# ScalarE fills one more mask, and the score is turned twice: an attention and feed-forward kernel

## The diff under test

In every step that also outputs a batch (`has.o`, steps 3 to 16 of those that have a y side, 14 in all), ACT fills bank 1 of the y side as a third fill, and PE's mask matmul on that bank is gone. PE's wait for the fills counts three of them per step instead of two. The score, which took one transpose into 128 columns of bank 1, is now turned into two neighbouring blocks of 128 columns, in every step with a y side; in steps with the fill these two matmuls run without the start flag. VectorE still reads only the first block.

```diff
                     fill(sy[0], shuty_l[:, :], filledy1)
                     act.wait_ge(h2_t_ready, n - 1)
                     fill(sy[2], shuty_l[:, :], filledy1)
+                    if has.o:
+                        fill(sy[1], shuty_l[:, :], filledy1)
...
                     at_least(pe, out_ready, n - 2)
-                    pe.transpose(sy[1][:, D:D + P], score_wide[:, :], ident[:, :]).then_inc(score_in_psum, 1)
+                    for k in range(KC):
+                        ins = pe.matmul(sy[1][:, D + k * P:D + (k + 1) * P], score_wide[:, :], ident[:, :], start=not has.o, stop=True,
+                                        is_transpose=True, skip_group_check=True)
+                    ins.then_inc(score_in_psum, 1)
...
                 if has.y:
-                    add_mask(sy[1], shuty_l[:, :])
+                    if not has.o:
+                        add_mask(sy[1], shuty_l[:, :])
                     pe.wait_ge(qk_t_ready, n)
                     if has.f:
-                        pe.wait_ge(filledy1, 2 * n - 2)
+                        pe.wait_ge(filledy1, 3 * n - 4)
```

## What the kernel has to compute

```python
scores = x @ w_router
_, idx = jax.lax.top_k(scores, CAP)                 # CAP = 128: all rows, ordered
x_sel = jnp.take_along_axis(x, idx[:, :, None], axis=1)
h = rmsnorm(x_sel, g1)
q, k, v = ...                                       # from h @ W_qkv.T
att = jnp.einsum('bqhd,bkhd->bhqk', q, k) / math.sqrt(HD)
att = jnp.where(jnp.triu(ones, 1), -jnp.inf, att)
x_attn = (softmax(att) @ v) @ W_out.T
h2 = rmsnorm(x_sel + x_attn, g2)
x_ff = jax.nn.silu(h2 @ W1.T) * (h2 @ W2.T) @ W3.T
x_proc = x_sel + x_attn + x_ff
```

## The kernel as it stood

| | |
|---|---|
| median of three runs | 477.09 us (475.55 to 481.46) |
| the profiled execution | 477.16 us, span 475.4 us |
| granted clock of PE, mean | 0.996 of full speed |
| busy, share of the span | PE 90%, PEld 67%, DVE 74%, ACT 59%, POOL 38% |
| chain that ended last | PE 66%, DVE 15%, issue 10%, ACT 3%, DMA 3% |
| step of the pipeline in the steady stretch | 22.31 us (262.40 to 284.71) |

### Its profile

The page is one execution under the profiler, slowest core; times in us unless marked ns, Lnnn a source line. Parts: engine busy times, 40 slices in busy tenths (PEclk is TensorE's granted clock), DMA queues, the critical chain, the costliest instruction groups (busy, mean ns, idle before and its releaser), DMA issues.

```text
span 475.4 us, 11780 instructions
## 1 busy us (share of the span) xinstructions
PE 428.7 (90%) x4122; PEld 318.9 (67%) x4122; DVE 350.5 (74%) x1002; ACT 281.7 (59%) x594; POOL 180.6 (38%) x392
## 2 busy tenths in 40 slices
PE   0399998777799999999999999999999999999786
PEld 0144447654577778777777877878778777777665
DVE  6429770466779879797979797979788797978642
ACT  1034444636476767677677767676777676774431
POOL 4477664143434334342434333334343342320200
PEclk9999999999899999999999999999999999999999
DMA  8389945100001010101000000001010101000000
GB/s 310 112 273 382 333 167 195 34 22 14 22 14 34 15 35 12 44 2 42 22 22 22 22 22 22 22 22 33 11 33 11 44 0 44 0 13 1 13 11 12
DMA packets 16528, 29.31 MB, mean 62 GB/s; under 512 B 3054, under 2 KB 10392, under 8 KB 16248
## 3 DMA queue, kind: packets, MB, share of 16 engines
q1 hardware_dynamic: 12968, 21.51, 13.0%
q0 software_dynamic: 2384, 7.21, 5.3%
q10 hardware_dynamic: 1152, 0.28, 0.3%
HBM read 18.76 MB, written 8.13 MB: 57 GB/s over the span
## 4 chain that ended last, share of the span: by engine, by line
PE 66%; DVE 15%; issue 10%; ACT 3%; DMA 3%; POOL 2%; POOLq 0%; DVEq 0%
PE bank L782 13%; PE bank L823 12%; PE bank L832 10%; PE bank L740 9%; PE bank L761 6%; PE bank L802 4%; PE bank L810 3%; PE bank L774 2%; PE bank L728 2%; PE bank L788 2%; PE bank L795 2%; DVE mixed_blocks L1102 2%; DVE maxy_pad L1094 2%; DVE maxy_pad L1088 2%; DMA kv_raw<-kv_sorted,kv_index 1%
## 5 line engine op out<-in xcount | busy, mean ns | idle before, releaser
L622 ACT ACTIVATE bank<-shut_now 128x512 f32<-128x512 bf16 x116 | 67.9, 600 | 58.3 <-DVE maxx_pad L1088 39.5
L823 PEld LDWEIGHTS bank<-tile_ctx,w_pad 128*128 128x128 f32 x704 | 82.3, 192 | 15.3 <-issue 7.3
L823 PE MATMUL bank<-tile_ctx,w_pad 128*128 128x128 f32 x704 | 89.7, 280 | 3.1 <-DVE tile_ctx L1177 2.6
L1088 DVE TENSOR_REDUCE maxy_pad<-bank 128x4 f32<-128x512 f32 x64 | 40.7, 678 | 28.8 <-PE bank L782 28.8
L832 PE MATMUL bank<-w_pad,tile_ctx 128*128 128x256 f32 x192 | 55.3, 404 | 0.0
L1088 DVE TENSOR_REDUCE maxx_pad<-bank 128x4 f32<-128x512 f32 x64 | 40.9, 685 | 18.4 <-PE bank L782 18.4
L518 POOL TENSOR_TENSOR powy_out<-powy_in,neg_half 128x2 f32<-128x2 f32 x16 | 11.5, 719 | 99.1 <-DVE powy_in L1156 99.1
L740 PE MATMUL bank<-wkv_sb,tile_ctx_t 128*128 x92 | 44.6, 610 | 0.3 <-issue 0.3
L832 PEld LDWEIGHTS bank<-w_pad,tile_ctx 128*128 128x128 f32 x192 | 32.5, 188 | 16.0 <-issue 13.6
L622 ACT ACTIVATE bank<-shuty_t 128x512 f32<-128x512 bf16 x64 | 38.1, 598 | 7.5 <-DVE maxy_pad L1088 5.4
L617 ACT ACTIVATE probsy<-bank 128x512 f32<-128x512 f32 x64 | 33.1, 604 | 7.1 <-PE bank L795 7.1
(11 more groups left out here) (190 smaller groups left out, 903.6 us busy)
## 6 DMA issues: line engine op xcount, KB each, us to landing
wkv_sb<-in_wkv SPq DMA_DIRECT2D x1, 4096.0 KB, 13.5
kv_sorted<-probsx SPq DMA_DIRECT2D x12, 256.0 KB, 7.4
kv_sorted<-probsy SPq DMA_DIRECT2D x11, 256.0 KB, 6.8
x_all<-in_x SPq DMA_DIRECT2D x4, 512.0 KB, 9.0
qx_t<-wkv_sb SPq DMA_DIRECT2D x16, 128.0 KB, 2.0
out<-tile_ctx SPq DMA_DIRECT2D x16, 128.0 KB, 1.7
time_rows<-in_times SPq DMA_DIRECT2D x1, 1024.0 KB, 5.7
wqkv_sb<-in_wqkv_t SPq DMA_DIRECT2D x1, 768.0 KB, 10.3
```

The costliest lines, as they stand in the source:

```text
L622: act.activation(bk[:, :].rearrange("p (c m) -> p c m", c=C), mask.unsqueeze(1).to_broadcast([P, C, P]), ACT.Copy, scale=NEG).then_inc(don ...
L823: ins = pe.matmul(bk[:, j * P:(j + 1) * P], w[:, k, c * P:(c + 1) * P], h2_t[:, k, :], start=(j + k == 0), stop=(k == KC - 1), skip_group_ ...
L1088: ins = dve.tensor_reduce(pad[:, :, g, 0], side[g][:, :].rearrange("p (c m) -> p c m", c=C), AX.X, ALU.max)
```

## Timing with the edit

Run time went up by 2.0%.

The changed kernel took 487.44 us (median of 4 runs, 484.73 to 487.82) against 476.32 us for the kernel before (4 runs, 474.87 to 481.46); the ratio is 1.0202 with a 95% interval of 1.0151 to 1.0252. Repeated later against other runs of before it took 485.12 us (ratio 1.0153, 1.0107 to 1.0199). So it is slower in both; whether by more than 2% the first measurement leaves open, and the second says no. The ratios leave out the few executions that were over 1.5% longer than the fastest of their kernel (one of before took 717 us at a granted clock of 0.57), and they aren't exactly the quotient of the two medians. The profiled execution took 487.82 us, its span is 486.0 us (475.4 before).

The account below looks back on a forecast made before the run. It took TensorE to hold nearly all of the chain, with the score products waiting for ACT's fills. 0.56 + 0.14 = 0.70 us for 14 batches, 9.8 us, taken as 8: 477.1 + 8 = 485.1 us, range 479.5 to 488.5.

Parts of the forecast that it names:

- The mask matmul taken from TensorE is worth nothing: TensorE's 0.32 us mask matmul on the down projection's bank is hidden: the y side's score products wait for ACT's second fill.
- The third fill costs 0.56 us per step: Behind ACT's two fills, which took 1.12 us, a third delays the y side's score products by 0.56 us.
- The second turn costs 0.14 us per step, all of it reaching the mask: One more 128-column matmul ahead of VectorE's ranking adds 0.1 to 0.16 us, all reaching the mask and the fills.
- The exponentials of the x side come later but stay hidden: The x side's exponentials, begun at 266.70, start 0.56 us later but hide behind the later score products.
- The sum: Third fill 0.56 plus second turn 0.14 makes 0.70 us for each of 14 batches, 9.8 us.
- The discount from 9.8 to 8 us: Part of the 9.8 us may be caught up in the VectorE stretches behind, so 8 us was taken.
- The premise that nearly all of a step's chain lies on TensorE: In the steady stretch one batch takes 22.31 us, and nearly all of its chain of waits lies on TensorE.

## Afterwards

### Why the prediction was right

The main cause of the measured time is that the score products of the self-attention (the y side) can't begin before all of their bank masks are in place, and that ACT's fills already ended last among these, or level with PE's. The third fill adds 0.52 us there (1.64 us for three against 1.12 for two), in each of 14 steps, and nothing behind takes it up. With the fill alone, and the score turned once, a pair of steady steps was 1.03 us longer than before; with the second turn alone it was 0.08 us longer; with both, 1.11. A third fill of half the length made the pair 0.42 us shorter again. And the same ACT operation with nobody waiting for it made it 0.12 us longer than before: it is the wait that costs, not ACT's work.

- **The mask matmul taken from TensorE is worth nothing.** Predicted from the start of the products at the end of the second fill. Right to 0.05 us: in the kernel before, the products began 0.05 to 0.06 us after the second fill in every steady step, so without the mask matmul they could have begun only that much earlier. The prediction called the matmul hidden; it was hidden in every second step, with 0.08 us to spare, and ended level with the fill in the others. Without it and with the longer fills, PE idles 0.83 us of a step ahead of the products; by the prediction's own times it would be 266.81 + 0.56 − 266.56 = 0.81 us.
- **The third fill costs 0.56 us per step.** The cause was right, the size a little high: 0.52 us. The prediction took half of the time of two fills, but one fill alone takes 0.60 us, two 1.12 and three 1.64, so that each further one adds 0.52. The Trainium skill, "ScalarE: Activation LUTs", section "What ACT_TABLE_LOAD costs", has an activation with immediate scale and bias at 186 ns plus 0.833 ns per element, with 93 ns of overlap back to back. Worked out from it, a further fill of 512 elements is an estimated 186 + 427 − 93 = 520 ns. The trace agrees: 1.64 − 1.12 = 0.52 us.
- **The second turn costs 0.14 us per step, all of it reaching the mask.** This term was mis-sized. The ranking did start 0.11 us later, but only 0.04 us per step arrived (0.08 us in every second step): VectorE's last operation on the mask took 0.24 us where it had taken 0.36 in one step and 0.28 in the next. With the turn alone this came out the same way.
- **The exponentials of the x side come later but stay hidden.** Right: with the change they begin 0.11 us ahead of the products, as before, and both begin about 0.5 us later behind the ranking. Even with the operation that nobody waits for, where they began 0.40 us after the products, the step was only 0.06 us longer.
- **The sum.** 0.70 us were predicted for a step and 0.555 measured, 9.8 and 7.8 us for 14 steps. The discount from 9.8 to 8 us was given for a part that might be caught up in the VectorE stretches behind, and no part is: with the fill alone a pair of steps grew by 1.03 us for two fills of 0.52. The discount happened to make up for the two terms that were too large, so that the predicted 8 us meets the 7.8 of the steps is in part luck. The predicted 485 us lies 2.4 us below the first measurement (487.44) and at the second (485.12). The premise that nearly all of a step's chain lies on TensorE was too strong: it is 17.2 of 22.31 us, and most of the rest is VectorE's. The sum doesn't use it.
- **Not predicted: about 3 us of the first measurement.** In its profile, 1.35 us lay ahead of the first step with the fill, 1.23 of them ahead of anything that the change touches. And the last of the 14 steps took 21.49 us against 19.48. Its products and up projection took 1.51 and 2.84 us where they took 1.15 and 1.61 before, at a granted clock down to 0.53. With that step put back to the form of before it still took 21.09 us with the clock down, so the wait in this step isn't what brings the drop, as far as that one profile shows. What does is open. All four profiles with the full third fill in the steady steps have it, and the profiles of before, of the turn alone, of the unwaited operation and of the half fill don't. Steady steps with more idle time of PE, and a later arrival at this step (at 450.6 us or later, against 448.3 or earlier), both go with it, and no run tells the two apart. Drops of this kind stand elsewhere too, before the change as well (0.83 between 120 and 130 us), and the mean clock of 25 runs of before went from 0.979 to 0.996.

### What to carry to other kernels

When work moves from the bottleneck engine to an idle one, ask which of the two ends last at the point where their results meet. Here PE had 90% and ACT 59% of the span, yet at this point ACT's fill ended last, or level with PE, so moving 0.32 us of PE work cost 0.52 us per step. To see whether it's an operation or the wait for it that costs, put the same operation on the queue with nobody waiting.

Compare kernels by the length of their steady steps where there are any. In the two profiles of the changed kernel they agreed within 0.02 us, and they showed effects of 0.08 us in 45, while its median moved by 2.3 us between two measurements. Where only whole runs can be compared, compare those of equal granted clock: the second turn alone seemed to save 0.4%, and cost 0.6 us at equal clock.

### What the runs showed of the hardware

- VectorE's 128x128 bf16 subtraction on the mask took a time that goes with how long before it POOL had begun to split the keys: 0.36 us at 0.19 us behind POOL (242.65 and 242.84, before), 0.28 at 0.27 us (265.06 and 265.33, before), 0.24 at 0.29 us (246.15 and 246.44, after) and 0.24 at 0.38 us (269.07 and 269.45, after). That the two engines get in each other's way there is likely, and not shown: no run moved POOL's work.
- In the last step with a self-attention, TensorE's clock fell to its lower level after PE had been idle for 0.59 us (this step alone in the form of before), and stayed up when it had been idle for 1.11 us at the same place (third fill of half the length). The nearest idle gap alone doesn't tell whether the clock drops.
